# A 3x3 convolution on TensorE: five products per pair of output columns in place of six

## The chip, the cores and the metric
The kernel runs on one core of a Trainium2 chip. The metric is the device time of one execution in microseconds (us). All data is float32.

## What is computed
The input x has 8 images of 32 channels and 64 x 64 pixels. Two residual layers follow one another:

```python
x = x + _L0_conv_ref(_gn(x), ...)   # spectral layer: FFT, 32x32 low modes mixed per mode, inverse FFT, 1x1 convolution
x = x + _L1_conv_ref(_gn(x), ...)   # attention over 16 kernels per image, then a 3x3 convolution
```

`_gn` subtracts the mean and divides by the standard deviation of each channel of each image. In the second layer the channel means of an image give attention weights over 16 kernel sets, so each image gets its own 32 x 32 x 3 x 3 kernel (an inverse 3x3 FFT of the weighted sum, clipped), its own 3x3 convolution with zero padding, and a bias and a scale per channel. The change touches this last convolution alone:

```python
out = lax.conv_general_dilated(xr, kr, window_strides=(1, 1), padding=[(1, 1), (1, 1)], ..., feature_group_count=b)
```

## The kernel before
The stages before the convolution are matrix products with DFT matrices: forward over h (`f1`) and w (`f2`), the mixing per mode (`mix`), the 1x1 convolution (`fc`), inverse over h (`i1`) and w (`i2`). VectorE adds x to each half bank of `i2` (`add_x`), which gives the intermediate image `xa`; the eight images are handled in two groups of four (group 0: images 0 to 3; group 1: 4 to 7).

For the convolution, `xa` (in `y_buf`) holds for each image 128 partitions = 4 row phases j x 32 channels, and in each partition 16 row quadruples of 66 columns, padded with the image's mean at both ends. `xb` (in `w_buf`) is the same with the two halves of the partitions exchanged and shifted by a row; SyncE copies it with DMAs (L328, L329). A matmul takes 128 partitions (four row phases; the fourth weight block is zero) and gives 32 output channels for one of four output row phases. The four phases j are four matmuls on four 32-column strips of the array, and they run side by side. Here "a product" means these four matmuls, over 512 columns, for one set of weights. TensorE runs each float32 matmul as two instructions, so a product has 8 MATMUL records. `conv(b, half)` handles 8 of the 16 row quadruples x 64 columns = 512 columns, with the three horizontal taps kw = 0, 1, 2, each with its weights `cw[r][:, b, kw, :]`: 3 products, so 6 per image and 48 in all. ScalarE evicts half 0 and VectorE half 1 of each image into `ost` (in `bd_buf`) with the bias added (`out_copy`), and SyncE stores each image with four DMAs (L338).

The weights of a group come from a chain. `sum_rows(g)` sums the group's statistics on TensorE, VectorE and ScalarE take variance and standard deviation, `logits(g)`, ScalarE's exponentials and `spread(g)` give the attention weights, `aggregate(g)` (L938) sums the 16 kernel sets on TensorE, and `kernels(g)` on VectorE (L723 to L739) divides, clips, transposes, scales, copies the result into `cw[0]` (12 copies, L737) and sums it over the taps (`ksum_ready`). ScalarE makes the 12 copies into `cw[1]` (`weights(g)`, L504). `mean_through_kernels(g)` (L946) on TensorE waits for `ksum_ready`; VectorE's `bias_total(g)` and with it the evictions of the group wait for that.

The order on each engine is the order in which the code is written, and an engine executes it strictly. TensorE's steps of the chain for group 1 stand between the products of group 0: `conv(0, 1)`, `sum_rows(1)`, `conv(1, 0)`, `logits(1)`, `conv(1, 1)`, `spread(1)`, `conv(2, 0)`, `aggregate(1)`, `conv(2, 1)`, `conv(3, 0)`, `mean_through_kernels(1)`, `conv(3, 1)`, and from there the images 4 to 7 with nothing between them.

PSUM: three slots of two banks rotate over the stages and the images; `take_slot` waits for the readers of the slot's earlier user. GpSimd computes the inverse 3x3 FFT of the kernel sets (L380, L383) and is done long before the convolution.

## Time and profile before
| | us |
|---|---|
| median of 2 runs | 147.35 (145.3 and 149.41) |
| the profiled execution, its own time | 146.65 |
| its span, first to last instruction | 144.8 |
| TensorE busy | 128.0 (88%) |
| VectorE, ScalarE, GpSimd busy | 79.4, 65.0, 44.0 |
| first matmul of the convolution | at 94.0 |
| end of the convolution's last matmul group | at 140.3 |

The profile is one execution. "PE" is TensorE's matmuls, "PEld" its weight loads, DVE VectorE, ACT ScalarE, POOL GpSimd, SP SyncE. The busy share of PE counts overlapped matmuls, so the distance between starts says more than the mean length of a record. The chain of waits follows the last instruction back to what released it. The time outside the span is 146.65 - 144.8 = 1.85 us.

### The profile page before, as it was taken

The page shows a single profiled execution, that of the slowest core. Times are in us where ns is not written, and L with a number is a line of the kernel's source. Part 1 is how long each engine was busy: PE and PEld are TensorE (multiplying, and loading weights), DVE is VectorE, ACT ScalarE, POOL GpSimd, SP SyncE. Part 2 cuts the span into 40 slices and gives each one's busy share as a digit, 9 for nine tenths or more (in the row PEclk, how much of TensorE's full clock was granted, in tenths as well). Part 3 has the DMA queues.
Part 4 walks back from the last instruction along what each step waited for, and adds up shares of the span by engine and source line. Part 5 has one row for each costly group of instructions (what it writes and reads, how often), then busy time and mean ns, then how long its engine had stood idle before and what let it go on. Part 6 is the DMA issues. An engine that isn't in the chain of part 4 may idle for free.

```text
span 144.8 us, 4794 instructions
## 1 busy us (share of the span) xinstructions
PE 128.0 (88%) x2076; PEld 94.0 (65%) x2076; DVE 79.4 (55%) x198; ACT 65.0 (45%) x130; POOL 44.0 (30%) x40
## 2 busy tenths in 40 slices
PE   0799999989997579799999989997999999999970
PEld 0789989889997569799999878932235223332310
DVE  0088669799869515534388478995742842201220
ACT  0485647468963026433167732499620661011010
POOL 7980000049899999997000000000000000000000
PEclk9999999999999999999999999999999999999999
DMA  4999979999200277888716997394988018363384
GB/s 94 263 266 229 237 150 345 382 402 406 70 2 5 50 177 175 181 189 186 179 45 139 182 172 92 82 181 75 176 159 186 23 25 180 85 147 83 79 177 98
DMA packets 70372, 23.07 MB, mean 159 GB/s; under 512 B 67408, under 2 KB 67664, under 8 KB 70352
## 3 DMA queue, kind: packets, MB, share of 16 engines
q1 hardware_dynamic: 70352, 22.78, 67.9%
q8 instruction: 16, 0.26, 0.7%
q14 instruction: 4, 0.03, 0.1%
HBM read 14.38 MB, written 4.19 MB: 128 GB/s over the span
## 4 chain that ended last, share of the span: by engine, by line
PE 73%; DVE 7%; ACT 7%; issue 6%; DMA 3%; SPq 1%; DVEq 0%; ACTq 0%
PE slot L965 22%; PE slot L816 10%; PE slot L895 10%; PE slot L908 7%; PE slot L875 6%; PE slot L838 5%; PE slot L884 4%; DMA x_buf<-x 3%; ACT conv_w L504 2%; ACT q_buf L481 2%; DVE y_buf L650 2%; PE slot L842 2%; DVE conv_w L737 2%; PE aggp L938 1%; PE aggp L838 1%
## 5 line engine op out<-in xcount | busy, mean ns | idle before, releaser
L965 PE MATMUL slot<-w_buf,conv_w 128*32 128x512 f32 x192 | 42.3, 593 | 0.0
L965 PE MATMUL slot<-y_buf,conv_w 128*32 128x512 f32 x192 | 42.2, 593 | 0.0
L965 PEld LDWEIGHTS slot<-w_buf,conv_w 128*32 128x32 f32 x192 | 12.1, 109 | 22.1 <-issue 21.9
L816 PE MATMUL slot<-cst,x_buf 128*64 128x64 f32 x512 | 18.7, 236 | 5.0 <-DMA x_buf<-x 4.7
L816 PEld LDWEIGHTS slot<-cst,x_buf 128*64 128x64 f32 x512 | 17.9, 150 | 5.5 <-issue 5.2
L761 DVE TENSOR_SCALAR bd_buf<-slot,st 128x512 f32<-128x512 f32 x8 | 6.0, 748 | 19.9 <-PE slot L965 19.9
L908 PE MATMUL slot<-cst,t_buf 128*128 128x128 f32 x128 | 15.5, 278 | 0.8 <-issue 0.8
L908 PEld LDWEIGHTS slot<-cst,t_buf 128*128 128x128 f32 x128 | 14.7, 192 | 1.4 <-issue 1.2
L895 PE MATMUL slot<-cst,r_buf 128*64 128x128 f32 x256 | 14.6, 274 | 0.7 <-ACT r_buf L466 0.7
L895 PEld LDWEIGHTS slot<-cst,r_buf 128*64 128x64 f32 x256 | 13.9, 137 | 1.0 <-ACT r_buf L466 0.9
L557 DVE TENSOR_REDUCE row_sq<-q_buf 128x16 f32<-128x1024 f32 (+1 forms) x9 | 9.8, 1094 | 8.0 <-ACT q_buf L436 7.9
L481 ACT ACTIVATE q_buf<-y_buf 128x512 f32<-128x512 f32 x16 | 9.9, 622 | 7.8 <-DVE y_buf L650 7.8
L513 ACT ACTIVATE bd_buf<-slot,st 128x512 f32<-128x512 f32 x8 | 5.3, 681 | 17.5 <-PE slot L965 13.1
L650 DVE SCALAR_TENSOR_TENSOR y_buf<-slot,stat,x_buf 128x512 f32<-128x512 f32 x16 | 11.2, 747 | 2.4 <-PE slot L908 2.4
L965 PEld LDWEIGHTS slot<-y_buf,conv_w 128*32 128x32 f32 x192 | 10.6, 109 | 2.6 <-issue 2.6
L504 ACT ACTIVATE conv_w<-kern 32x96 f32<-32x96 f32 x24 | 6.7, 280 | 9.8 <-DVE kern L732 9.2
L640 DVE COPY t_buf<-slot 128x512 f32<-128x512 f32 x8 | 5.5, 692 | 8.2 <-PE slot L895 8.2
L362 POOL MEMSET x_buf<- 128x4096 f32 x1 | 3.5, 3517 | 20.5 <-DVE bd_buf L607 20.5
L436 ACT ACTIVATE q_buf<-x_buf 128x1024 f32<-128x1024 f32 (+1 forms) x9 | 8.5, 955 | 0.0
L472 ACT ACTIVATE t_buf<-slot 128x512 f32<-128x512 f32 x8 | 4.8, 594 | 8.2 <-PE slot L895 8.2
L884 PE MATMUL slot<-fc_diag,q_buf 128*128 128x128 f32 x64 | 7.4, 276 | 1.0 <-DVE q_buf L616 1.0
L884 PEld LDWEIGHTS slot<-fc_diag,q_buf 128*128 128x128 f32 x64 | 7.2, 192 | 1.1 <-issue 1.1
(117 smaller groups left out, 188.7 us busy)
## 6 DMA issues: line engine op xcount, KB each, us to landing
x_buf<-x SPq DMA_DIRECT2D x16, 256.0 KB, 4.5
w_buf<-w_modes SPq DMA_DIRECT2D x4, 1024.0 KB, 9.9
x_buf<-x SPq DMA_DIRECT2D x32, 128.0 KB, 3.2
w_buf<-y_buf SPq DMA_DIRECT2D x16, 256.0 KB, 5.6
out<-bd_buf SPq DMA_DIRECT2D x28, 128.0 KB, 2.8
t_buf<-dft_w SPq DMA_DIRECT2D x1, 1152.0 KB, 15.2
out<-bd_buf SPq DMA_DIRECT2D x8, 64.0 KB, 1.9
cst<-consts SPq DMA_DIRECT2D x1, 388.0 KB, 9.5
```

Source lines behind the costliest of these rows:

```text
L436: act.activation(sq, src, ACT.Square).then_inc(sq_ready, 1)
L481: act.activation(sq_trash[:, 512 * y:512 * y + 512].rearrange("p (u w) -> p u w", u=8), xa[:, 4 * g + 2 * y + x, 8 * half:8 * half + 8, 1: ...
L504: act.activation(conv_w[1][32 * j:32 * j + 32, 96 * (4 * g + i):96 * (4 * g + i) + 96], kt[32 * i:32 * i + 32, 96 * kh:96 * kh + 96], ACT. ...
L557: nc.vector.tensor_reduce(dst, sq, AX_X, ALU.add).then_inc(sq_used, 1)
L650: nc.vector.scalar_tensor_tensor(out=xa[:, b, us, 1:W + 1], in0=ps[:, :, y, :], scalar=mean1[:, b:b + 1], in1=xr[:, b, us, :], op0=ALU.sub ...
L816: last = pe.matmul(ps[64 * ri:64 * ri + 64, col:col + 64], x_part(k)[:, i, q, :], const("fwd_h")[:, 64 * ri:64 * ri + 64], start=True, sto ...
L838: last = pe.matmul(ps[:, col:col + 64], y_rows[:, b, f:f + 4, :].rearrange("w g c -> w (g c)"), const("fwd_w")[:, 0:64], start=True, stop= ...
L875: last = pe.matmul(ps[32 * nq:32 * nq + 32, col:col + 64], modes[:, ml, n, 32 * xx:32 * xx + 32], bd[ml][:, :, xx, n].rearrange("p g b r - ...
L884: last = pe.matmul(ps[:, 512 * half + 128 * bb:512 * half + 128 * bb + 128], mixed[:, 2 * k + half, 2 * bb:2 * bb + 2].rearrange("p b m g ...
L895: last = pe.matmul(ps[64 * ri:64 * ri + 64, 128 * i:128 * i + 128], r_modes[:, g, c0 + i].rearrange("p y n -> p (y n)"), const(matrix), st ...
L908: last = pe.matmul(ps[:, 128 * u:128 * u + 128], t_rows[:, g, x, h:h + 4, :].rearrange("p j c -> p (j c)"), const("inv_w"), start=True, st ...
L965: last = pe.matmul(ps[32 * j:32 * j + 32, 512 * half:512 * half + 512], cw[r][:, b, kw, :], src[:, b, u:u + 8, kw:kw + W], start=(kw == 0) ...
```

## The change
With P the padded row, an output pair at columns 2q and 2q + 1 is W0 P[2q] + W1 P[2q+1] + W2 P[2q+2] and W0 P[2q+1] + W1 P[2q+2] + W2 P[2q+3]. The change computes S[q] = P[2q+1] + P[2q+2] and the product W1 S[q] once for both. The even column then needs W0 P[2q] and (W2 - W1) P[2q+2] more, the odd one (W0 - W1) P[2q+1] and W2 P[2q+3]. Each of the five products covers all 16 row quadruples x 32 pairs = 512 columns, so an image takes 5 products of the same size in place of 6, and the whole batch 40 in place of 48.

What moves with it:
- GpSimd adds the column pairs: four operations of 128 x 1024 (two images each) that write `sa` into `x_buf` once `xa` is there (`s_ready`). SyncE copies the exchanged `sb_of` with 16 DMAs, in between those of `xb` and ahead of all stores.
- The matmuls of the four products of even and odd columns read `xa` and `xb` with a step of two columns (`col:col + W - 1:2`).
- The weights of an image are five blocks of 32 columns: W1, W0, W2 and the two differences. `kernels(g)` has one more VectorE operation (192 columns) in its chain, and the 12 copies on each of VectorE and ScalarE move 160 columns in place of 96. `pads(g)` has two more small operations.
- `conv(b, n)` has three steps: n = 0 is the shared product (1), n = 1 the even columns (2), n = 2 the odd ones (2), each into a bank of its own, and six banks rotate. The last step of image 7 is cut in two halves of 256 columns.
- ScalarE evicts the shared bank with the bias into `shared`; VectorE adds it to the even and the odd bank, two operations of 512 per image, and writes every other column of `ost`. The stores of the last image are issued by SyncE and ScalarE, two each per half.
- On VectorE `bias_total(0)` stands ahead of the last `add_x`, and `out_copy(0)` ahead of `variance(1)`. On ScalarE `out_copy(0)` stands ahead of `squares(7, 7)`.
- On TensorE the small steps of the chain stand between the new steps, as the last part of the diff shows.

```diff
+        shared = q_buf[:, 2560:3584].rearrange("p (s n) -> p s n", s=2)
...
-        cw = [t[:].rearrange("p (b k o) -> p b k o", b=B, k=3) for t in conv_w]
+        cw = [t[:].rearrange("p (b k o) -> p b k o", b=B, k=5) for t in conv_w]
+        sa = x_buf[:, 0:4096].rearrange("p (b u q) -> p b u q", b=B, u=UB)
+        sb_of = [t[:, 0:4 * (UB + 1) * 32].rearrange("p (b u q) -> p b u q", b=4, u=UB + 1) for t in (t_buf, r_buf)]
...
-        users += [("conv", b) for b in range(B)]
...
+        def conv_bank(b, n):
+
+            half, bank = divmod((3 * b + n) % 6, 2)
+            return slot[slot_of["i2", 5 + half]][:, 512 * bank:512 * bank + 512]
...
+        def store(eng, b, j, us):
+
+            eng.dma_start(out[b].rearrange("c (u j) w -> j c u w", j=4)[j, :, us],
+                          ost[32 * j:32 * j + 32, b % 2].rearrange("c (u w) -> c u w", w=W)[:, us]
+                          ).then_inc(stored[b % 2], 16)
...
+                if n in (3, 5, 7):
+                    for i in ((0, 2, 1, 3) if n == 3 else (4, 6) if n == 5 else (5, 7)):
+                        sp.wait_ge(s_ready, 2 * (i // 4) + i % 2 + 1)
+                        sp.dma_start(sb_of[i // 4][0:64, i % 4, 1:UB + 1], sa[64:128, i]).then_inc(sb_in[i], 16)
+                        sp.dma_start(sb_of[i // 4][64:128, i % 4, 0:UB], sa[0:64, i]).then_inc(sb_in[i], 16)
             for b in range(B):
-                sp.wait_ge(out_act, b + 1)
                 parts = 2 if b == B - 1 else 1
                 for n in range(parts):
-                    if n == parts - 1:
-                        sp.wait_ge(out_dve, b + 1)
-                    us = slice(UB // parts * n, UB // parts * (n + 1))
-                    for j in range(4):
-                        sp.dma_start(out[b].rearrange("c (u j) w -> j c u w", j=4)[j, :, us],
-                                     ost[32 * j:32 * j + 32, b % 2].rearrange("c (u w) -> c u w", w=W)[:, us]
-                                     ).then_inc(stored[b % 2], 16)
+                    sp.wait_ge(out_dve, 2 * b + 2 + n)
+                    for j in range(4 // parts):
+                        store(sp, b, j, slice(UB // parts * n, UB // parts * (n + 1)))
...
-                return tap[:, :, 3 * kh:3 * kh + 3, :].rearrange("p k t i -> p t k i")
+                return tap[:, :, kh:9:3, :].rearrange("p k t i -> p t k i")
...
+            for g in range(2):
+                for k in range(2):
+                    gp.wait_ge(xa_ready, 8 * g + (4 * k + 4 if g else 8))
+                    bs = slice(4 * g + k, 4 * g + k + 3, 2)
+                    nc.gpsimd.tensor_tensor(sa[:, bs], xa[:, bs, :, 1:W + 1:2], xa[:, bs, :, 2:W + 2:2],
+                                            ALU.add).then_inc(s_ready, 1)
...
+                kt = kern[:, 576:1056].rearrange("p (k h o) -> p k h o", k=5, h=3)
                 for i in range(4):
...
+                        act.activation(cw[1][32 * j:32 * j + 32, 4 * g + i], kt[32 * i:32 * i + 32, :, kh],
+                                       ACT.Copy).then_inc(w1_ready, 1)
 
             def out_copy(b):
-                act.wait_ge(conv_done, 2 * b + 1)
+                act.wait_ge(conv_done, 3 * b + 1)
                 if b % 4 == 0:
                     act.wait_ge(bias_ready, b // 4 + 1)
                 if b >= 2:
-                    act.wait_ge(stored[b % 2], 64 * (b // 2))
-                act.activation(ost[:, b % 2, 0:512], slot[slot_of["conv", b]][:, 0:512], ACT.Identity,
+                    act.wait_ge(out_dve, 2 * b - 2)
+                act.activation(shared[:, b % 2], conv_bank(b, 0), ACT.Identity,
...
+            out_copy(0)
             squares(7, 7)
...
+            for n in range(2):
+                act.wait_ge(out_dve, 2 * B + n)
+                for j in (2, 3):
+                    store(act, B - 1, j, slice(UB // 2 * n, UB // 2 * (n + 1)))
...
+                sets = kt.rearrange("p (k h o) -> p k h o", k=5, h=3)
...
+                chain(nc.vector.tensor_tensor(sets[:, 1, 1], sets[:, 1, 1], eye32, ALU.add))
+                nc.vector.tensor_tensor(sets[:, 3:5], sets[:, 0:3:2], sets[:, 1:2].broadcast_to([128, 2, 3, 32]),
+                                        ALU.subtract).then_inc(kern_ready, 1)
                 v.wait_ge(kern_ready, g + 1)
                 for i in range(4):
                     for kh in range(3):
-                        at = 96 * (4 * g + i)
-                        nc.vector.tensor_copy(conv_w[0][32 * kh:32 * kh + 32, at:at + 96],
-                                              kt[32 * i:32 * i + 32, 96 * kh:96 * kh + 96]).then_inc(w0_ready, 1)
-                nc.vector.tensor_reduce(ks, kt.rearrange("p (t o) -> p o t", t=9), AX_X, ALU.add).then_inc(ksum_ready, 1)
+                        nc.vector.tensor_copy(cw[0][32 * kh:32 * kh + 32, 4 * g + i],
+                                              sets[32 * i:32 * i + 32, :, kh]).then_inc(w0_ready, 1)
+                nc.vector.tensor_reduce(ks, kt[:, 0:288].rearrange("p (t o) -> p o t", t=9), AX_X, ALU.add).then_inc(ksum_ready, 1)
...
+                nc.vector.tensor_scalar(sb_of[g][0:64, :, 0], bcast(mean[0:64], 32), 2.0, None, ALU.mult)
+                nc.vector.tensor_scalar(sb_of[g][64:128, :, UB], bcast(mean[64:128], 32), 2.0, None,
+                                        ALU.mult).then_inc(pads_ready, 1)
...
-                v.wait_ge(conv_done, 2 * b + 2)
-                if b % 4 == 0:
-                    v.wait_ge(bias_ready, b // 4 + 1)
+                rows = ost[:, b % 2].rearrange("p (u q y) -> p u q y", u=UB, y=2)
+                common = shared[:, b % 2].rearrange("p (u q) -> p u q", u=UB)
+                v.wait_ge(out_act, b + 1)
                 if b >= 2:
                     v.wait_ge(stored[b % 2], 64 * (b // 2))
-                nc.vector.tensor_scalar(ost[:, b % 2, 512:1024], slot[slot_of["conv", b]][:, 512:1024],
-                                        g2["btot"][:, b // 4, b % 4:b % 4 + 1], None, ALU.add).then_inc(out_dve, 1)
+                for y in range(2):
+                    parts = 2 if (b, y) == (B - 1, 1) else 1
+                    for n in range(parts):
+                        us = slice(UB // parts * n, UB // parts * (n + 1))
+                        own = conv_bank(b, 1 + y + n).rearrange("p (u q) -> p u q", u=UB)
+                        v.wait_ge(conv_done, 3 * b + 2 + y + n)
+                        nc.vector.tensor_tensor(rows[:, us, :, y], own[:, us], common[:, us], ALU.add).then_inc(out_dve, 1)
...
+            bias_total(0)
             add_x(7)
             row_sums(1)
-            bias_total(0)
+            out_copy(0)
...
+            def conv(b, n, rows=slice(0, UB)):
+
+                g, i = divmod(b, 4)
+                u0, u1 = rows.start, rows.stop
+                if n == 0:
+                    if i == 0:
                         pe.wait_ge(w_zero, 2)
                         pe.wait_ge(pads_ready, g + 1)
                     pe.wait_ge(w0_ready, 3 * (b + 1))
                     pe.wait_ge(w1_ready, 3 * (b + 1))
+                    pe.wait_ge(s_ready, 2 * g + i % 2 + 1)
+                    pe.wait_ge(sb_in[b], 32)
+                if n == 1:
                     pe.wait_ge(xb_in[b], 32)
-                    take_slot(pe, ("conv", b))
-                ps = slot[slot_of["conv", b]]
-                u0 = 8 * half
-                for kw in range(3):
-                    for j, (r, src, u) in enumerate(((1, xb, u0), (0, xa, u0), (1, xa, u0), (0, xb, u0 + 1))):
-                        last = pe.matmul(ps[32 * j:32 * j + 32, 512 * half:512 * half + 512], cw[r][:, b, kw, :],
-                                         src[:, b, u:u + 8, kw:kw + W], start=(kw == 0), stop=(kw == 2))
+                if b < 2:
+                    pe.wait_ge(xa_ready, 2 * (6 + (3 * b + n) // 2))
+                elif n == 0:
+                    pe.wait_ge(out_act, b - 1)
+                else:
+                    pe.wait_ge(out_dve, 2 * (b - 2) + n)
+                if u0:
+                    pe.wait_ge(out_act, b)
+                ps = conv_bank(b, n + (u0 > 0))
+                terms = (((1, None),), ((0, 0), (4, 2)), ((3, 1), (2, 3)))[n]
+                for k, col in terms:
+                    for j, (r, shifted, u) in enumerate(((1, True, 0), (0, False, 0), (1, False, 0), (0, True, 1))):
+                        if col is None:
+                            src = sb_of[g][:, i, u + u0:u + u1] if shifted else sa[:, b, u0:u1]
+                        else:
+                            src = (xb if shifted else xa)[:, b, u + u0:u + u1, col:col + W - 1:2]
+                        last = pe.matmul(ps[32 * j:32 * j + 32, 32 * u0:32 * u1], cw[r][:, b, k, :], src,
+                                         start=(k == terms[0][0]), stop=(k == terms[-1][0]))
                 last.then_inc(conv_done, 1)
...
             conv(0, 0)
+            conv(0, 1)
             mean_through_kernels(0)
-            conv(0, 1)
+            conv(0, 2)
+            conv(1, 0)
+            conv(1, 1)
             sum_rows(1)
-            conv(1, 0)
+            conv(1, 2)
             logits(1)
-            conv(1, 1)
+            conv(2, 0)
+            conv(2, 1)
             spread(1)
-            conv(2, 0)
+            conv(2, 2)
             aggregate(1)
-            conv(2, 1)
             conv(3, 0)
+            conv(3, 1)
             mean_through_kernels(1)
-            conv(3, 1)
+            conv(3, 2)
             for b in range(4, B):
                 conv(b, 0)
                 conv(b, 1)
+                if b < B - 1:
+                    conv(b, 2)
+            conv(B - 1, 2, slice(0, UB // 2))
+            conv(B - 1, 2, slice(UB // 2, UB))
```

On TensorE, from `aggregate(1)` (L938) to `mean_through_kernels(1)` (L946). Before (w_buf is `xb`, y_buf is `xa`; each row or pair of rows is a run of matmuls of the convolution on L965):

```order
L938 MATMUL aggp<-taps,q_buf 128x289 x4
L965 MATMUL slot<-w_buf,conv_w 32x512
L965 MATMUL slot<-y_buf,conv_w 32x512 x2
...
L965 MATMUL slot<-w_buf,conv_w 32x512 x2
L965 MATMUL slot<-y_buf,conv_w 32x512 x2
L965 MATMUL slot<-w_buf,conv_w 32x512
L946 MATMUL small<-st,kern 32x4 x4
```

24 matmuls of 512 columns, six products, stand between the two. Now (L971 is the former L938, L979 the former L946, t_buf and x_buf hold the sums `sb_of` and `sa`):

```order
L971 MATMUL aggp<-taps,q_buf 128x289 x4
L1013 MATMUL slot<-t_buf,conv_w 32x512
L1013 MATMUL slot<-x_buf,conv_w 32x512 x2
L1013 MATMUL slot<-t_buf,conv_w 32x512
L1013 MATMUL slot<-w_buf,conv_w 32x512
L1013 MATMUL slot<-y_buf,conv_w 32x512 x2
L1013 MATMUL slot<-w_buf,conv_w 32x512 x2
L1013 MATMUL slot<-y_buf,conv_w 32x512 x2
L1013 MATMUL slot<-w_buf,conv_w 32x512
L979 MATMUL small<-st,kern 32x4 x4
```

12 matmuls, three products, are left between them. On VectorE, from the end of `kernels(0)` to `variance(1)`, now (L764 is the sum over the taps, L674 `add_x`, L780 `bias_total`, L795 `out_copy`, L693 the first of `variance`):

```order
L764 TENSOR_REDUCE kern<-kern 128x32
L674 SCALAR_TENSOR_TENSOR y_buf,st<-slot,stat,x_buf 128x8x64 x2
L780 TENSOR_TENSOR st<-st,small 128x4
L674 SCALAR_TENSOR_TENSOR y_buf,st<-slot,stat,x_buf 128x8x64 x2
L688 TENSOR_REDUCE st<-st 128x4
L795 TENSOR_TENSOR bd_buf<-slot,q_buf 128x512 x2
L693 TENSOR_REDUCE st<-small 128x8
```

`bias_total(0)` stood behind the row sums before, and `out_copy(0)` behind `pads(1)`.

## Rows read from the trace of the kernel before
**Rows 1.** The page's busy shares, and the granted clock of TensorE in its 40 slices
```profile
PE 128.0 (88%) x2076; PEld 94.0 (65%) x2076; DVE 79.4 (55%) x198; ACT 65.0 (45%) x130; POOL 44.0 (30%) x40
...
PEclk9999999999999999999999999999999999999999
```

**Rows 2.** A stage in the middle of the convolution; the first row names the columns
```profile
core 0: us, PE busy (x) PEld busy (x) DVE busy (x) ACT busy (x) POOL busy (x), PEclk, DMA share, GB/s
...
118.00:124.00 6.00, 6.00 (x60) 1.84 (x56) 0.75 (x1) 0.90 (x2) 0.00 (x0) 1.00 0.70 152
```

**Rows 3.** Chain that ended last, second half of the convolution: start us, length us, what
```profile
109.11 2.16 PE aggp L938 x8
...
111.30 0.18 DVE st L723
...
113.06 0.20 DVE kern L732
...
116.07 0.67 DVE kern L739
...
116.78 0.25 PE small L946 x8
117.03 23.25 PE slot L965 x214
...
140.31 0.75 DVE bd_buf L761
```

**Rows 4.** Groups by form: busy us, mean ns, then the idle time before and its releaser
```profile
L504 ACT ACTIVATE conv_w<-kern 32x96 f32<-32x96 f32 x24 | 6.7, 280 | 9.8 <-DVE kern L732 9.2
...
L761 DVE TENSOR_SCALAR bd_buf<-slot,st 128x512 f32<-128x512 f32 x8 | 6.0, 748 | 19.9 <-PE slot L965 19.9
...
L380 POOL TENSOR_TENSOR bd_buf<-t_buf 128x384 f32<-128x384 f32 x4 | 5.2, 1303 | 0.9 <-PE slot L875 0.6
...
L737 DVE COPY conv_w<-kern 32x96 f32<-32x96 f32 x24 | 4.8, 201 | 0.8
...
L472 ACT ACTIVATE t_buf<-slot 128x512 f32<-128x512 f32 x8 | 4.8, 594 | 8.2 <-PE slot L895 8.2
...
L634 DVE COPY r_buf<-slot 128x256 f32<-128x256 f32 x8 | 4.3, 609 | 4.4 <-PE slot L884 4.4
...
L728 DVE SCALAR_TENSOR_TENSOR kern<-kern,scale_in 128x288 f32<-128x288 f32 x2 | 0.9, 458 | 0.1
...
L747 DVE COPY w_buf<-st 64x256 f32<-64x256 f32 x2 | 0.6, 276 | 0.0
...
L732 DVE TENSOR_TENSOR kern<-kern,cst 128x32 f32<-128x32 f32 x2 | 0.4, 193 | 0.1
```

**Rows 5.** Timeline at the first products: start us, length us, engine, line, idle before
```profile
92.78 3.63 ACT L504 ACTIVATE conv_w<-kern 32x96 f32<-32x96 f32 x12 [1.87 <-DVE kern L732]
...
94.01 0.11 PEld L965 LDWEIGHTS slot<-w_buf,conv_w 128*32 128x32 f32 x1
...
96.16 0.74 DVE L650 SCALAR_TENSOR_TENSOR y_buf<-slot,stat,x_buf 128x512 f32<-128x512 f32 x1
...
100.39 0.37 PE L919 MATMUL small<-st,cst 128*128 128x16 f32 x2 [0.94 <-ACT q_buf L481]
```

**Rows 6.** The chain at the frequency mixing, where the moving operand comes in pairs
```profile
36.58 2.15 PE slot L875 x124
```

**Rows 7.** Windows with TensorE idle; columns as in Rows 2
```profile
2.00:4.00 2.00, 0.00 (x0) 0.00 (x0) 0.00 (x0) 0.00 (x0) 2.00 (x1) 1.00 0.89 208
...
48.00:50.00 2.00, 0.42 (x28) 0.25 (x18) 1.23 (x4) 0.00 (x0) 1.83 (x3) 1.00 0.11 26
```

**Rows 8.** SyncE's store issues: ns min/median/max, first and last start
```profile
L338 SPq DMA_DIRECT2D out<-bd_buf x36: 362/629/1022, 104.9 to 142.5; - x36
```

**Rows 9.** Timeline of the last add_x of group 0 and an xb copy
```profile
77.98 0.74 DVE L650 SCALAR_TENSOR_TENSOR y_buf<-slot,stat,x_buf 128x512 f32<-128x512 f32 x1
...
84.06 1.28 SPq L329 DMA_DIRECT2D w_buf<-y_buf  x1
```

31 lines of the change are left out of this document (10 added, 21 removed).

## The prediction
> **What bounds the kernel now.** I read the page first: TensorE is busy for 128 of 144.8 us and the clock row is at the top in all 40 slices [rows 1]. Then the windows of the convolution: in a stage of 6 us TensorE works for 6.00, VectorE for 0.75, ScalarE for 0.90, GpSimd not at all [rows 2]. Then the chain of waits, to see whether the end hangs on TensorE or on a store: it ends with 23.25 us of the convolution's matmuls without a gap, one eviction, and the last stores [rows 3]. So the convolution is bound by TensorE, and a product less is worth its full length as long as TensorE is not held up by something else. The 214 records are those that the trace kept of 27 products (three of image 3, 24 of images 4 to 7): 23.25 / 27 = **0.861 us per product**.
>
> Between 94 and 117 us, where the weights of group 1 are made, TensorE is also full but for two places: 0.94 us before `sum_rows(1)`, which waits for ScalarE's squares [rows 5], and a little before `mean_through_kernels(1)`. There `aggregate(1)` ends at 109.11 + 2.16 = 111.27, six products follow (5.17), and the mean starts at 116.78 [rows 3]: 5.51 - 5.17 = 0.34 us idle. This is the place to watch.
>
> **The change part by part.**
>
> *Eight products less:* 48 become 40, of the same 512 columns: 8 x 0.861 = **-6.89 us** of TensorE time. This rests on the step of two columns of the moving operand being free. No row has exactly that. From below it is free. From above: the mixing's moving operand comes in pairs of adjacent words with long hops between them, two columns for each piece fetched, and its 124 records of 64 columns take 2.15 us, 17.3 ns each [rows 6]. The convolution needs 0.861 / 8 = 108 ns for 512 columns, so 13.5 ns for 64. The ratio 1.28 is an upper bound for pairs, since small matmuls also pay for their issue. I take 1.0. The Trainium skill ("SBUF — State Buffer", the passage on cachelines) says that accesses keep full bandwidth if at least two of them hit the same 16-byte line; a step of 8 bytes does. By that rule this term stays as it is.
>
> *The mean loses its cover.* In the new order three products stand between `aggregate(1)` and `mean_through_kernels(1)`, where six stood. The VectorE work between them does not shrink; it grows. The added subtraction of 192 columns: 32 columns take 193 ns and 288 take 458 [rows 4], so some 0.36 us in between, with its gap 0.4. The 12 copies of 160 columns in place of 96: 96 take 201 ns and a copy of 256 takes 276 [rows 4], 0.47 ns per column, 64 x 0.47 = 30 ns, times 12 = 0.36. VectorE's sum over the taps ends at 116.07 + 0.67 = 116.74 and the mean starts right behind it at 116.78 [rows 3], so the 5.51 us from the end of `aggregate(1)` are VectorE's already. They become 5.51 + 0.4 + 0.36 = 6.27. TensorE has 3 x 0.861 = 2.58 us to do and idles 3.69, against 0.34: **+3.35 us**. All products behind the mean wait with it, since TensorE keeps its order. From below this could be +2.6 (both additions free), from above +4.2 (copies in proportion to their columns, 134 ns more each).
>
> *The first product starts later.* Its weights need the subtraction (0.4) and three longer copies on ScalarE. 96 columns take 280 ns and 512 take 594 [rows 4], 0.75 ns per column, 48 ns each, 0.15 together. TensorE starts at 94.01 now, after the third copy (92.78 + 3 x 0.30) [rows 5]; with 0.05 for the two additional small pads ahead, **+0.6 us**.
>
> *Group 0's statistics hand-over.* `conv(0, 2)` writes into the bank that `add_x(6)` reads. VectorE's sum over the taps ends 0.9 us later than before, and `add_x(6)` (now starting at 96.16 [rows 5], 1.4 us for its two parts) is over at 98.5. TensorE comes out of the third product and the mean at 97.55, so it idles 0.95 us. Before, it idled 0.94 at `sum_rows(1)`; that wait is now covered, because five more products stand ahead of it and the squares end at about 102. Net **0**. `bias_total(0)` in front of `add_x(7)` costs nothing more: the mean it waits for is done at 97.6, before `add_x(6)` ends. Without that order it would have cost the wait. The remaining chain to `spread(1)` is ready within 0.1 us of when TensorE gets there: **+0.1**.
>
> *GpSimd and SyncE.* The pair sums have as nearest row a strided 384-column addition of 1303 ns [rows 4], 3.4 ns per column, 3.5 us per operation. Group 0's image data is ready at 78.7 and SyncE is busy with `xb` up to 85.3 [rows 9]; both sums are done by 85.7. SyncE then issues eight DMAs of the stores' size, 0.63 us each as a store takes [rows 8], over by 91; at 1.28 us each, as an `xb` copy takes [rows 9], the pair that the first product needs is still issued by 88. If this cover were gone, each us of delay would be one of the end. Group 1's sums and copies have until 120 us. The stores come behind these copies on SyncE, at about 108, and VectorE needs the first of them landed only for image 2 at 119. Cost 0.
>
> *Evictions.* ScalarE does one of 512 per image, VectorE two additions, each 748 ns like the present one [rows 4], at worst 1.22 us if writing every other column costs what the scattered write of 256 columns in 609 ns does (2.38 ns per column) [rows 4]. Per image 1.5 to 2.4 us beside TensorE's 4.3. `out_copy(1)` then stands ahead of `kernels(1)` on VectorE from 108.9, over by 111.4 at worst, while `aggregate(1)` ends near 112. Cost 0.
>
> *The tail.* Now the last product ends at 140.28, the eviction takes 0.75, and four stores follow, the last issued at 142.5 [rows 3, 8], 2.2 us after the product. The last addition is half as long (-0.3), and each of two engines issues two stores behind it, where SyncE issued four of some 0.45 us: **-1.0 us** (0 to -1.4).
>
> Sum: -6.89 + 3.35 + 0.6 + 0.1 - 1.0 = **-3.84 us**. Against the profiled execution's own 146.65 this gives **142.8 us**; its span goes from 144.8 to 141.0. The median of the two runs is 147.35, 0.7 above the profiled one, with 4 us between the two; I keep 142.8. A change of 2% is about what can be told from none here: 2.9 us.
>
> **The rivals.**
>
> 1. *The clock falls in the new gap.* 3.7 us is longer than the idle time in any row here but the start's. Against it: the granted clock is 1.00 (2.4 GHz) with TensorE idle for most of 48 to 50 us, and already from 2 to 4 us, when it had done nothing [rows 7]. If it fell to 1.2 GHz, each product would take 0.861 us more until it rose. At least the two products right behind the mean pay (+1.7), at most all 22 of them (+19); taking two to four, +1.7 to +3.4: about **145.3 us**. The Trainium skill ("TensorE: Matmul & The Clock Gate", HAM oscillation) warns of just such gaps; by that rule the time is this rival's. The trace here neither shows a drop nor a gap this long.
>
> 2. *The step of two columns is not free (slower).* 32 of the 40 products read with it, and about 28 of them lie where nothing absorbs the extra. The gain of 3.84 is gone at 0.14 us more for each (16%); the kernel is slower by over 2% from 0.24 us (28%), which is the bound from the mixing. At a factor of 1.4 it is 28 x 0.34 = 9.6 us: **152.4 us**; at 2, 167. Against it speaks only that the mixing with its hops stays below 1.28.
>
> 3. *The mean is not the bound.* If the additions are free or `kernels(1)` starts earlier because the chain is ready ahead of TensorE, the gap is nearer 2.6 and the tail gives its 1.4: **140.8 us**. For it: both additions were sized from rows of other shapes. Against it: three products of cover are missing whatever they cost.
>
> 4. *A transfer or a bank is late* (`sb_in` of image 0, stores behind the copies, or GpSimd slowing VectorE while it sums pairs beside `kernels(0)`): 1 to 3 us, **144.8 us**.
>
> **The numbers.** The forecast has 60% (own range 141.4 to 144.3). Rival 1 has 13%, rival 2 12%, rival 3 7%, rival 4 8%. The predicted time is 142.8. The range runs from 139.8, which takes in rival 3 and the spread of single runs, to 147.2, which takes in rivals 1 and 4 and the mild half of rival 2. Faster by over 2%: 0.53 of the forecast, 0.04 of rival 1, 0.07, 0.01 of rival 4, and none of rival 2: 0.65. Slower by over 2%: 0.08 of rival 2, 0.01 each of rivals 1 and 4: 0.10. Within 2%: 0.25.
>
> **What would show each step.** Windows of images 4 to 7 with TensorE full and 4.3 us from one image to the next (two records of a strided matmul no further apart than those of the shared product) show the first term right; 5 us or more shows rival 2. `mean_through_kernels(1)` with VectorE's sum over the taps as releaser and 3.7 us idle before it shows the second; a gap under 2 us shows it wrong. A granted clock under 1.00 behind it is rival 1. The first product at 94.6 shows the third term; the last product ending at 137.4 with the end 3.5 us later shows the tail. The prediction is wrong if the pair sums' DMAs release the first product, or if TensorE waits for evictions between images 4 and 7.

## The result

The changed kernel takes **150.09 us** (median of 11 runs, 148.38 to 156.47), the kernel before 146.73 (10 runs, 145.3 to 149.41). The ratio is 1.021, with a 95% interval from 1.016 to 1.026. I had forecast 142.8 us and 65% for faster: it is slower, by 3.1 us, where 3.8 less was forecast (that it is slower by more than 2% the interval does not settle). The profiled execution is one of the longer ones: 150.81 us, span 149.0, mean granted clock 0.972; six other runs had 0.984 to 0.988 and took 148.4 to 150.4. Ratios here leave out the executions that took over 1.5% more than the fastest of their kernel, among them those in which the clock was lower over long stretches (0.96 and less, some 6 us more).

The page of the changed kernel, shares and slices, to be held against [rows 1]:

```profile
PE 126.0 (85%) x2028; PEld 93.5 (63%) x2028; DVE 90.5 (61%) x213; ACT 66.9 (45%) x130; POOL 52.5 (35%) x44
PE   0889996999997479899999799659999539999980
...
PEclk9999999999999999999999999999999965999998
```

TensorE's row has a hole in slices 32 and 33, and the clock row has one too. The end of the chain of waits shows what stands there:

```profile
121.10 0.65 DVE kern L764
...
121.80 0.29 PE small L979 x8
122.08 22.81 PE slot L1013 x181
...
144.92 0.43 DVE bd_buf L795
```

In [rows 3] the last stretch of matmuls took 23.25 us for 27 products. Now 22 products take 22.81. At 0.861 each they should take 18.9.

TensorE's timeline (start, duration, engine, line, idle before and what ended it in brackets) gives the marks by which the two traces can be laid beside each other:

```profile
88.62 2.12 PE L971 MATMUL aggp<-taps,q_buf 128*128 128x289 f32 x8
95.49 0.59 PE L1013 MATMUL slot<-t_buf,conv_w 128*32 128x512 f32 x1 [1.18 <-DVE conv_w L762]
98.92 0.24 PE L979 MATMUL small<-st,kern 128*32 128x4 f32 x8 [0.47 <-DVE kern L764]
112.37 2.22 PE L971 MATMUL aggp<-taps,q_buf 128*128 128x289 f32 x8
121.80 0.29 PE L979 MATMUL small<-st,kern 128*32 128x4 f32 x8 [4.35 <-DVE kern L764]
```

The same marks of the kernel before: `aggregate(0)` at 88.39, the first product at 94.01, `mean_through_kernels(0)` at 96.61, `aggregate(1)` at 109.04, `mean_through_kernels(1)` at 116.78, the last eviction at 140.31, the end at 144.8. Differences of these marks are a far sharper measure than the total, because everything ahead of `aggregate(0)` is the same code in all kernels here and yet moves: two profiles of one and the same kernel (e1 and e10 below) have this mark 3.1 us apart, at 87.25 and 90.39, and differ by 0.01 us between it and the last eviction.

The kernels by these marks, us; "stage" is from `aggregate(0)` to the start of the last eviction:

| | ahead | to first product | to mean(0) | to aggregate(1) | to mean(1) | to last eviction | stage | tail |
|---|---|---|---|---|---|---|---|---|
| before | 88.39 | 5.62 | 2.60 | 12.43 | 7.74 | 23.53 | 51.92 | 4.49 |
| changed | 88.62 | 6.87 | 3.43 | 13.45 | 9.43 | 23.12 | **56.30** | 4.08 |
| the forecast's difference | 0 | +0.6 | 0 | +0.1 | +0.77 | -4.31 | -2.84 | -1.0 |
| the measured difference | +0.23 | +1.25 | +0.83 | +1.02 | +1.69 | -0.41 | +4.38 | -0.41 |
| e2 filler | 87.83 | 6.86 | 3.42 | 13.48 | 9.46 | 20.55 | 53.77 | 4.10 |
| e3 unit step | 87.73 | 6.86 | 3.42 | 12.98 | 9.42 | 21.39 | 54.07 | 4.20 |
| e5 one run | 87.31 | 6.86 | 2.71 | 13.34 | 8.52 | 23.17 | 54.60 | 4.09 |
| e6 GpSimd later | 88.18 | 6.18 | 3.44 | 13.48 | 9.42 | 22.87 | 55.39 | 4.13 |
| e9 all together | 87.52 | 6.19 | 2.74 | 13.47 | 11.39 | 14.60 | **48.39** | 4.09 |
| e12 the same, unit step | 88.35 | 6.18 | 2.58 | 13.00 | 10.93 | 13.86 | 46.55 | 4.90 |

(In e9 and e12 the mean of group 1 stands three products later, which moves 3 products from one column to the next.) Every column came out worse than forecast. The largest miss, 3.9 us, is in the last stretch, where the saving of five of the eight products should have shown.

The windows there, two us each (busy time by engine with the number of records, granted clock, DMA share):

```profile
118.00:120.00 2.00, 0.00 (x0) 0.00 (x0) 1.81 (x7) 1.85 (x7) 0.00 (x0) 1.00 0.01 3
120.00:122.00 2.00, 0.20 (x12) 0.20 (x16) 1.62 (x5) 1.90 (x6) 0.00 (x0) 0.58 0.00 0
122.00:124.00 2.00, 2.00 (x20) 0.48 (x16) 1.96 (x4) 0.57 (x1) 0.00 (x0) 0.50 0.00 0
124.00:126.00 2.00, 2.00 (x12) 0.38 (x8) 0.39 (x1) 0.00 (x0) 0.00 (x0) 0.50 0.50 116
126.00:128.00 2.00, 2.00 (x16) 0.50 (x12) 0.30 (x1) 0.68 (x1) 0.00 (x0) 0.71 0.61 137
128.00:130.00 2.00, 2.00 (x24) 0.60 (x20) 0.69 (x1) 0.00 (x1) 0.00 (x0) 1.00 0.92 192
```

TensorE has been idle since 117.45 (121.80 less 4.35) when the granted clock goes from 1.00 to 0.50, the lower of its levels (1.2 GHz). It stays there for over 5 us of full work: 2 us hold 12 to 20 records, and 24 once it is back. That is rival 1. And the products themselves have two speeds (a product is two instructions for each of its four matmuls; "a half" is one of the two, on all four strips):

```profile
130.38 0.66 PE L1013 MATMUL slot<-y_buf,conv_w 128*32 128x512 f32 x2
130.83 0.60 PE L1013 MATMUL slot<-r_buf,conv_w 128*32 128x512 f32 x2
131.25 0.60 PE L1013 MATMUL slot<-r_buf,conv_w 128*32 128x512 f32 x2
131.68 0.63 PE L1013 MATMUL slot<-w_buf,conv_w 128*32 128x512 f32 x2
132.15 0.64 PE L1013 MATMUL slot<-w_buf,conv_w 128*32 128x512 f32 x2
132.62 0.64 PE L1013 MATMUL slot<-w_buf,conv_w 128*32 128x512 f32 x2
```

A half of the shared product, which reads `sa` and `sb_of` (`x_buf`, `r_buf`) in unit steps, is followed by the next after 0.42 to 0.43 us, as before. A half of a product that reads every second column (`w_buf`, `y_buf`) is followed after some 0.465 (0.47 in these rows): 0.93 us per product against 0.861.

### The profile page after: what moved, and what is told of

Same layout as the page of the kernel before. It is cut to its first block, busy times and chain, and to the rows that moved or that the text cites. A ratio compares the mean times of both kernels' runs of the same rounds, so it can differ in the third digit from the quotient of the medians.

```text
span 149.0 us, 4735 instructions
## 1 busy us (share of the span) xinstructions
PE 126.0 (85%) x2028; PEld 93.5 (63%) x2028; DVE 90.5 (61%) x213; ACT 66.9 (45%) x130; POOL 52.5 (35%) x44
## 4 chain that ended last, share of the span: by engine, by line
PE 71%; DVE 15%; issue 6%; DMA 2%; ACT 2%; SPq 1%; DVEq 0%; ACTq 0%
PE slot L1013 23%; PE slot L928 10%; PE slot L849 9%; PE slot L908 6%; PE slot L941 6%; PE slot L871 5%; DVE conv_w L762 5%; PE slot L917 4%; DVE y_buf L674 3%; DMA x_buf<-x 2%; PE slot L875 2%; PE aggp L971 1%; PE aggp L871 1%; PE small L871 1%; DVE kern L752 1%
## 5 line engine op out<-in xcount | busy, mean ns | idle before, releaser
L1013 PE MATMUL slot<-w_buf,conv_w 128*32 128x512 f32 (+1 forms) x136 | 33.7, 627 | 1.1 <-DVE y_buf L674 1.1
L1013 PE MATMUL slot<-y_buf,conv_w 128*32 128x512 f32 (+1 forms) x136 | 33.7, 628 | 0.0
L795 DVE TENSOR_TENSOR bd_buf<-slot,q_buf 128x512 f32<-128x512 f32 (+1 forms) x17 | 10.9, 658 | 15.7 <-PE slot L1013 14.8
L1013 PEld LDWEIGHTS slot<-w_buf,conv_w 128*32 128x32 f32 x136 | 8.5, 114 | 18.4 <-issue 16.8
L438 POOL TENSOR_TENSOR x_buf<-y_buf 128x1024 f32<-128x1024 f32 x4 | 7.7, 1938 | 27.7 <-DVE y_buf L674 27.7
L533 ACT ACTIVATE q_buf<-slot,st 128x512 f32<-128x512 f32 x8 | 5.4, 682 | 16.5 <-PE slot L1013 16.5
L674 DVE SCALAR_TENSOR_TENSOR y_buf<-slot,stat,x_buf 128x512 f32<-128x512 f32 x16 | 11.3, 749 | 2.4 <-PE slot L941 2.4
L524 ACT ACTIVATE conv_w<-kern 32x160 f32<-32x160 f32 x24 | 8.0, 334 | 10.4 <-DVE kern L757 9.8
L1013 PE MATMUL slot<-x_buf,conv_w 128*32 128x512 f32 x32 | 9.2, 654 | 0.0
L1013 PEld LDWEIGHTS slot<-y_buf,conv_w 128*32 128x32 f32 x136 | 7.9, 114 | 1.2 <-issue 1.2
```

Source lines behind the costliest of these rows:

```text
L524: act.activation(cw[1][32 * j:32 * j + 32, 4 * g + i], kt[32 * i:32 * i + 32, :, kh], ACT.Copy).then_inc(w1_ready, 1)
L674: nc.vector.scalar_tensor_tensor(out=xa[:, b, us, 1:W + 1], in0=ps[:, :, y, :], scalar=mean1[:, b:b + 1], in1=xr[:, b, us, :], op0=ALU.sub ...
L795: nc.vector.tensor_tensor(rows[:, us, :, y], own[:, us], common[:, us], ALU.add).then_inc(out_dve, 1)
L1013: last = pe.matmul(ps[32 * j:32 * j + 32, 32 * u0:32 * u1], cw[r][:, b, k, :], src, start=(k == terms[0][0]), stop=(k == terms[-1][0]))
```

## The experiments

The theory after this comparison had five parts: (A) the gap before `mean_through_kernels(1)` and (B) the clock that falls in it; (C) 0.07 us for each of the 32 products at a step of two; (D) copies of the weights at 310 ns where 231 was forecast; and (F) VectorE slowed by GpSimd's pair sums in front of the first product. Against them stood rivals that put the time elsewhere, named in each expectation.

**e1: the mean of group 1 three products later.** TensorE then has six products of cover, as before; the two evictions of image 2 are put ahead of or into the weights of group 1, so that no bank is late.

```
# TensorE
             conv(3, 1)
-            mean_through_kernels(1)
             conv(3, 2)
 ...
                     conv(b, 2)
+                if b == 4:
+                    mean_through_kernels(1)
# ScalarE: out_copy(2) ahead of weights(1)
# VectorE: out_copy(2) behind the first three copies of kernels(1), not behind all
```

> Theory A (the time lost is mainly the gap before mean_through_kernels(1) and the half clock behind it): with the mean behind conv(4, 2), and out_copy(2) of both engines ahead of most of the weight copies, TensorE has eight products between aggregate(1) and the mean. The gap of 4.8 us and the 2.3 us that three products took more at the granted clock of 0.50 go: about 150.1 - 7 = 143 us, granted clock 1.00 throughout, a ratio to the kernel before of 0.97 to 0.98. Theory B (TensorE would only wait elsewhere, at the bank or the weights of image 4 or 5): the gap moves to conv(4, 0), conv(4, 1) or conv(5, 0) and at least 3 us of it stay: 146 us or more. Theory C (the strided products are the loss): 148 us or more.

Four runs from 143.49 to 150.83 us, too far apart for an interval; the profiled one took 143.93, with the clock at 1.00 in the windows where it was 0.50. **e10** is the same kernel again, for an interval:

> The same kernel as e1_reorder, for an interval: the mean of group 1 stands behind three more products, everything else as in the changed kernel. Theory (the gap of some 4.8 us and the clock that falls in it are worth 4.8 + 2 us, less what the store ring takes back): 143.7 us, ratio 0.982 against the kernel before. Rival (the two lower times of e1_reorder were chance): 147 us, ratio 1.00.

Ratio 0.991 (0.987 to 0.996), 145.63 us median of 12 runs: 1.3 us less than before, not the 2.7 that the two lower runs of e1 had shown. The marks tell why: the stage takes 50.27 us in the one and 50.26 in the other, but `aggregate(0)` starts at 87.25 and at 90.39. So taking away the gap, and the clock's fall with it, gives at least 6.0 us of the stage (56.30 to 50.27): A and B hold together. What now ends last is something new. VectorE's waits in e10 (what it waited for, us in total, times, longest):

```profile
DVE bd_buf L798 <- DMA out<-bd_buf: 8.5, 3, 3.8
```

The eviction waits for the landing of a store of two images earlier: `ost` has two places, and each landing takes 2.8 to 2.9 us behind four issues. In e9, where this wait is gone, `aggregate(1)` to the last eviction takes 25.99 us with a tail of 4.09; in e1 it takes 26.49 and 4.6. So the ring costs 1.0 us in e1 (31.07 us from `aggregate(1)` to the end against 30.08, though e9 has shorter copies too), and in e7, which differs from e9 behind this mark in the ring alone, 1.5 us (31.57).

**e2: the gap filled.** Five products whose result is thrown away keep TensorE busy while VectorE makes the weights; all else is as in the changed kernel.

```
             conv(3, 1)
+            pe.wait_ge(kern_ready, 2)
+            for _ in range(5):
+                for j in range(4):
+                    pe.matmul(aggp[32 * j:32 * j + 32, 0:512], cw[1][:, 0, 0, :], sa[:, 0], start=True, stop=True)
             mean_through_kernels(1)
```

> The changed kernel with five products more, whose results nobody reads, in a free bank in the gap before mean_through_kernels(1); all else is the same, so VectorE's chain still sets when the mean starts. Theory A1 (the clock falls because TensorE is idle in the gap): the granted clock stays 1.00 and conv(3, 2) and conv(4, 0) take 2.7 us in place of 5.1: 2.3 to 2.5 us less than the changed kernel, about 147.7 us, though 5 x 0.86 us of work were added. Theory A2 (the clock falls for another reason, such as the work before it): it falls again, and the time stays at 150 us. If the filler outlasts the chain, up to 0.5 us is added in either case.

147.62 us median, ratio 1.012 (1.005 to 1.019). The gap is as long as it was (9.46 us against 9.43 to the mean), but what follows takes 20.55 us instead of 23.12. The end of this kernel's chain, to be held against the changed kernel's above:

```profile
121.05 0.24 PE small L979 x8
121.30 20.28 PE slot L1013 x166
141.60 0.43 DVE bd_buf L795
```

The window behind the mean, at 0.50 in the changed kernel:

```profile
122.00:124.00 2.00, 2.00 (x24) 0.64 (x20) 1.91 (x4) 0.00 (x0) 0.00 (x0) 1.00 0.05 13
```

**B is worth 2.57 us** in the profiled execution of the changed kernel (mean clock 0.972). In a usual one it is less: six of the other eleven have 0.984 to 0.988, and the ratios of the two kernels, 1.021 and 1.012, are 1.4 us apart. That separates B from A, since here TensorE waits just as long for VectorE and only the clock differs.

**e4 and e11: the kernel before, with a gap.** The mean of group 1 is moved forward in the kernel with six products, one product group earlier (e4) or two (e11), so that nothing of the changed convolution is involved.

```
             aggregate(1)
+            mean_through_kernels(1)      # e11
             conv(2, 1)
+            mean_through_kernels(1)      # e4
             conv(3, 0)
-            mean_through_kernels(1)
             conv(3, 1)
```

> The kernel before with one step moved: mean_through_kernels(1) stands behind conv(2, 1) in place of behind conv(3, 0), so three products in place of six cover VectorE's chain. Theory A (gap and clock are worth what the trace of the change says, and need nothing of the pair sums): an idle time of 5.51 - 2.58 = 2.9 us before the mean in place of 0.34, 2.6 us lost. If the clock falls too, two to three products at half of it cost 1.7 to 2.6 us more: 149.3 to 152 us; if it does not fall at 2.9 us idle, 149.3 us and a granted clock of 1.00. Theory C: no loss over 1 us, 147.5 us.

148.71 us, ratio 1.017 (1.013 to 1.021). The idle row in TensorE's timeline:

```profile
115.91 0.25 PE L946 MATMUL small<-st,kern 128*32 128x4 f32 x8 [2.78 <-DVE kern L739]
```

The window behind it:

```profile
116.00:118.00 2.00, 2.00 (x28) 0.86 (x32) 0.58 (x2) 0.75 (x2) 0.00 (x0) 1.00 0.03 8
```

The stage grows by 2.69 us (51.92 to 54.61), almost all of it the gap's difference (2.78 - 0.23 = 2.55): the clock stays at 1.00.

> The kernel before with the mean of group 1 directly behind the aggregate, so all six products stand behind it: TensorE idles about 5.5 us there with the six-product algorithm and unit steps. It asks if the clock falls in a gap of this length whatever the products are. Theory (the fall is a matter of the idle time): 5.2 us more from the gap and 2 us more from the clock, granted clock about 0.5 for some 4 us behind the mean: 153.6 to 154 us, ratio 1.048. Rival (the fall needs the strided products of the changed kernel): clock 1.00 throughout, 151.6 us, ratio 1.035.

154.6 us, ratio 1.057 (1.051 to 1.064), above both expectations. With twice the gap the clock falls. The idle row, then the windows behind it:

```profile
116.62 0.29 PE L946 MATMUL small<-st,kern 128*32 128x4 f32 x8 [5.50 <-DVE kern L739]
```

```profile
116.00:118.00 2.00, 1.38 (x16) 0.51 (x20) 0.56 (x1) 1.41 (x4) 0.00 (x0) 0.50 0.00 0
118.00:120.00 2.00, 2.00 (x12) 0.39 (x8) 0.00 (x0) 0.00 (x0) 0.00 (x0) 0.50 0.03 8
```

From the mean to the last eviction it takes 31.65 us; 23.53 and six products of 0.861 would be 28.70. So the fall costs 2.95 us here, with six products and unit steps: it does not need the strided operand.

**e3: unit steps.** The products other than the shared one read 32 adjacent columns in place of every second one: as many columns, of other pixels.

```
-                            src = (xb if shifted else xa)[:, b, u + u0:u + u1, col:col + W - 1:2]
+                            src = (xb if shifted else xa)[:, b, u + u0:u + u1, col:col + W // 2]
```

> The changed kernel with the four even and odd products reading 32 adjacent columns in place of every second one, so the convolution's result is another; the number, size and order of all matmuls are the same. If the step of two columns is what makes a product 0.93 us long, the product falls to 0.86 us as the shared product's, 0.47 us between the halves becomes 0.43, and the time falls by up to 32 x 0.07 = 2.2 us less what the gap before the mean absorbs (2 products' worth there, 0.15): about 148 us. If it is the bank change or the mixed sources, the product stays at 0.93 us and the time at 150 us.

148.99 us median, ratio 1.010 (1.005 to 1.015). The stage is 2.23 us shorter; 32 x 0.07 = 2.2. The stretch between the mean and the end is disturbed by the clock in both kernels, and not by the same amount (in e3 the clock is back at 1.00 sooner), so the edit was repeated on the kernel without a gap (e12, below).

**e8: every fourth column**, 16 of them read twice in a row, to keep 512 per matmul.

```
+                            src = (xb if shifted else xa)[:, b, u + u0:u + u1, col:col + W - 3:4].unsqueeze(1).broadcast_to([128, 2, u1 - u0, W // 4])
```

> The changed kernel with the even and odd products reading every fourth column of each row (16 of them, each row read twice over), so the convolution's result is another; 512 columns per matmul still. With one word of 16 bytes used, theory H (the cost grows with the bytes stepped over): a product takes clearly more than the 0.93 us of step two; if it doubles, 32 x 0.8 = 26 us more, some 172 us. Theory I (any step costs the same once the words aren't adjacent): 0.93 us and 149.5 us.

172.71 us (one run). The timeline has both kinds of product beside each other:

```profile
141.65 1.09 PE L1013 MATMUL slot<-w_buf,conv_w 128*32 128x512 f32 x1
142.52 0.61 PE L1013 MATMUL slot<-r_buf,conv_w 128*32 128x512 f32 x1
...
143.40 1.07 PE L1013 MATMUL slot<-w_buf,conv_w 128*32 128x512 f32 x1
144.29 1.09 PE L1013 MATMUL slot<-y_buf,conv_w 128*32 128x512 f32 x2
```

A strided half takes 0.87 to 0.89 us (141.65 to 142.52, 143.40 to 144.29) where a half in unit steps takes 0.43: at a step of four the matmul runs at half speed. At a step of two it loses 8%. (e8 also reads each row twice and in runs of 16 columns where e3 has 32; no run separates that from the step.)

**e5: each copy of weights one run of 160.** The weights are laid out so that a copy takes 160 adjacent columns, where the changed kernel's copy takes five runs of 32 (`sets[32 * i:32 * i + 32, :, kh]`).

```
-                sets = kt.rearrange("p (k h o) -> p k h o", k=5, h=3)
+                sets = kt.rearrange("p (h k o) -> p k h o", k=5, h=3)
+                runs = kt.rearrange("p (h n) -> p h n", h=3)
 ...
-                        nc.vector.tensor_copy(cw[0][32 * kh:32 * kh + 32, 4 * g + i],
-                                              sets[32 * i:32 * i + 32, :, kh]).then_inc(w0_ready, 1)
+                        nc.vector.tensor_copy(conv_w[0][32 * kh:32 * kh + 32, at:at + 160],
+                                              runs[32 * i:32 * i + 32, kh]).then_inc(w0_ready, 1)
```

> The changed kernel with the five weight blocks of a kernel row side by side, so each of the 24 copies on VectorE reads and writes one run of 160 columns in place of five runs of 32. Theory D (the copy lost VectorE's double rate by its shape): a copy takes 201 + 64 x 0.47 = 231 ns in place of 310, the chain from aggregate(1) to the mean is 12 x 0.08 = 0.95 us shorter and the first product starts 0.24 us earlier: 1.2 us less in all, and less time at half clock, about 147.5 to 148.3 us against 149.5. Theory E (160 columns cost 310 ns in any shape): no change, 149.5 us.

147.35 us median, ratio 1.002 (0.997 to 1.007). The twelve copies of group 1 in VectorE's timeline, in the changed kernel and then here:

```profile
117.01 4.06 DVE L762 COPY conv_w<-kern 32x160 f32<-32x160 f32 x12
```

```profile
114.86 3.16 DVE L765 COPY conv_w<-kern 32x160 f32<-32x160 f32 x12
```

0.90 us less for group 1 (**D**), and the mean comes 0.91 earlier: 8.52 us behind `aggregate(1)` instead of 9.43. The edit also lays out the scaling and the sum over the taps anew; both keep their length for group 1 (0.47 and 0.65 us). The mean of group 0 no longer waits, and the stretch ahead of it falls from 3.43 us to 2.71. The first product does not come the expected 0.24 us earlier (6.86 us in both). VectorE's third copy comes 0.22 us sooner behind the start of the copies, but ScalarE's third, which the weights need too, does not: its copies take 334 ns in both kernels, and in both the first product starts some 0.3 us behind the third of them. The idle row is now at an edge:

```profile
118.74 0.29 PE L983 MATMUL small<-st,kern 128*32 128x4 f32 x8 [3.43 <-DVE kern L767]
```

The profiled execution has the fall. Two of the ten runs kept a mean clock of 1.000 and took 145.96 and 145.53 us; seven had 0.972 to 0.988 and took 146.70 to 148.76. With a gap of about this length the clock falls in some executions and not in others, to judge by these means.

**e6: GpSimd's pair sums of group 1 begin after the weights of group 0** instead of beside them.

```
                     gp.wait_ge(xa_ready, 8 * g + (4 * k + 4 if g else 8))
+                    if g and k == 0:
+                        gp.wait_ge(kern_ready, 1)
```

> The changed kernel with GpSimd's pair sum for images 4 and 6 waiting until kernels(0) has made its weights. Theory F (two VectorE operations with two SBUF inputs each, 1.14 us in place of 0.46 and 0.97 in place of 0.16, are held up by GpSimd's pair sums): the scaling of kernels(0) takes 0.46 us again and the first product starts 0.68 us earlier, 0.7 us less, 148.8 us; the 0.97 us one stays, since that sum isn't moved. Theory G (these are chance): no change of either. The copies behind it might now be the ones held up, and the gain be lost: then a copy takes over 0.31 us while GpSimd works.

Four runs from 148.37 to 155.26 us (median 151.71), ratio 1.019 (1.011 to 1.026): the total can't tell it from the changed kernel. The marks can: the first product comes 0.69 us earlier (6.87 to 6.18), with 0.49 us idle before it instead of 1.18, since one instruction has its old length back. In the changed kernel, and the same instruction here:

```profile
91.23 1.93 POOL L438 TENSOR_TENSOR x_buf<-y_buf 128x1024 f32<-128x1024 f32 x1 [8.35 <-DVE y_buf L674]
92.33 1.14 DVE L752 SCALAR_TENSOR_TENSOR kern<-kern,scale_in 128x288 f32<-128x288 f32 x1
```

```profile
91.89 0.46 DVE L754 SCALAR_TENSOR_TENSOR kern<-kern,scale_in 128x288 f32<-128x288 f32 x1
93.00 4.07 DVE L764 COPY conv_w<-kern 32x160 f32<-32x160 f32 x12
```

**F holds**: 0.68 us. The copies, which now lie beside GpSimd, stay at 310 ns.

**e7: e1, e5 and e6 together.**

> The reordered kernel (mean behind conv(4, 2), out_copy(2) ahead of the weight copies) with both of the above: one run per weight copy and the pair sum later. The reordered one took 143.7 us. With TensorE full between images, only what comes ahead of the first product counts still: 0.7 + 0.24 us. About 142.7 us, ratio 0.972 to 0.980 against the kernel before. If the stores of two images before hold up the evictions, 143.7 us remain.

145.08 us median, ratio 0.990 (0.986 to 0.994): no better than e1's edit alone (0.991). Two rows of the start of the convolution say why:

```profile
92.50 4.79 DVE L770 COPY conv_w<-kern 32x160 f32<-32x160 f32 x12
92.61 1.92 POOL L440 TENSOR_TENSOR x_buf<-y_buf 128x1024 f32<-128x1024 f32 x1 [10.69 <-DVE kern L762]
95.11 0.59 PE L1021 MATMUL slot<-t_buf,conv_w 128*32 128x512 f32 x1 [1.72 <-DVE conv_w L770]
```

The window row of the copies alone shows what makes the 4.79 us (columns: VectorE's busy time with the number of records, clock, DMA share, GB/s):

```profile
92.80:94.60 1.80, 1.80 (x1) 1.00 0.65 147
```

A single copy fills these 1.80 us. It is the second of the twelve; it takes 1.86 us and ends 0.10 us behind GpSimd's sum (92.61 + 1.92 = 94.53). The other eleven take 234 ns each, as without GpSimd. The five-run copies of e6 did not mind the sum. And the end hangs on the two places of the store ring, as in e1 (three waits, 8.3 us).

**e9: e7 with both mended.** GpSimd waits for the sum over the taps of group 0, and the store ring has four places.

```
                     if g and k == 0:
-                        gp.wait_ge(kern_ready, 1)
+                        gp.wait_ge(ksum_ready, 1)
 ...
-        ost = bd_buf[:, 0:2048].rearrange("p (s n) -> p s n", s=2)
+        ost = bd_buf[:].rearrange("p (s n) -> p s n", s=4)
```

> All of e7_all (145.1 us) with two further edits: GpSimd's first pair sum of group 1 waits for the sum over the taps of group 0 instead of for the finished weights, and the staging of the stores is four images deep instead of two. In e7_all the twelve copies of group 0 beside GpSimd took 4.8 us where the twelve of group 1 take 2.8, the first product started at 95.11 with 1.72 us idle before it, and the end hung on a store: the last eviction waited for the landing of an earlier one. Theory (both waits are on the path): the copies get back to some 0.24 us each, the first product starts 1.0 to 1.5 us earlier, and the end follows the last product directly, 0.5 to 1 us earlier: 142.5 to 143.2 us, ratio 0.975. Rival A (the head start is absorbed further on by the statistics hand-over, as TensorE then waits longer for VectorE's additions of x): only the tail gains, 144.3 us, ratio 0.984. Rival B (stores four deep collide with loads or the last stores are bound by the queue): 145 us, no change to e7_all.

**141.85 us** median (141.4 to 142.11, 6 runs), ratio 0.970 (0.966 to 0.974). The twelve copies take 3.16 us again, and the first product has 0.50 us idle before it; the last evictions wait for products, no longer for stores. The start in the timeline:

```profile
92.35 3.16 DVE L770 COPY conv_w<-kern 32x160 f32<-32x160 f32 x12
93.71 0.59 PE L1021 MATMUL slot<-t_buf,conv_w 128*32 128x512 f32 x1 [0.50 <-DVE conv_w L770]
```

VectorE's waits for the evictions:

```profile
DVE bd_buf L804 <- PE slot L1021: 7.8, 7, 2.1
```

**e12: e9 with unit steps**, the edit of e3.

> e9_best with the moving operand of the products other than the shared one read at a step of one column instead of two (the same number of columns, so these products are of the wrong pixels; it is for the time). Theory (a step of two costs 0.07 us per product, and in e9_best nothing hides it): 32 x 0.07 = 2.2 us less than e9_best, of which the products ahead of the mean of group 1 may hide some: 1.7 to 2.2 us less. Rival (the step costs nothing and the longer spacing of the records is of the profile only): as e9_best.

140.90 us median, ratio 0.965 (0.960 to 0.970): 0.95 us less than e9, little more than half of the lower number that the theory gave. By the marks the stage is 1.84 us shorter (48.39 to 46.55), which agrees with 32 x 0.07 less what the waits for VectorE absorb. But the tail is longer, 4.90 us against 4.09. The last matmul stretches of both chains, e9 first:

```profile
122.60 13.29 PE slot L1021 x125
```

```profile
122.34 12.54 PE slot L1021 x125
```

15 products of which 12 are strided: 0.75 / 12 = 0.063 us each. So **C holds at 0.06 to 0.07 us**. The rows of SyncE's last five store issues tell where the rest went, e9 first:

```profile
133.97 3.35 SPq L307 DMA_DIRECT2D out<-bd_buf  x5
```

```profile
133.89 3.47 SPq L307 DMA_DIRECT2D out<-bd_buf  x5
```

They end at 137.32 and 137.36, though the last eviction starts 1.01 us earlier in e12 (134.90 against 135.91). In e12 SyncE issues one store after the other without a pause from 133.2 us on; in e9 it stands still for 0.8 us before the last image's stores. From its last issue to the end it takes about as long in both (2.7 and 2.4 us). So the longer tail lies in the issues, by the trace; no run tests it.

## Why the prediction was wrong

Three steps failed. The step of two columns was taken as free (factor 1.0) and costs 1.08. The fall of the clock in the gap was left out of the sum, as a rival, and cost 2.57 us in the profile. And VectorE's chain was sized too short, in its copies and in what stands beside GpSimd. The mechanism of the main cost, the mean that loses its cover, was right, and so were the signs of the terms in the sum. Term by term, against the measured difference of each stretch:

- **"Eight products less: -6.89; I take 1.0" for the step of two.** This failed in its size. But 32 of 40 take 0.93 us, not 0.861: +2.2 us, of which the two products that stand in the mean's gap hide 0.14. My two bounds were 1 and 1.28; the truth is 1.08. The rule of the Trainium skill ("SBUF — State Buffer", the passage on cachelines) that I cited made it free, since a step of 8 bytes has two hits in each 16-byte line. The measurement decides: the large step agrees with it (every fourth column, one hit per line, twice the time in e8), the 8% does not follow from it. The same passage says that each access that crosses to a new line pays a penalty, without a size, and I had left that half out. Rival 2 was this mechanism, and it alone (28 x 0.07 = 2.0) stays below the 3.84 that it had to eat up.
- **"The mean loses its cover: +3.35."** The mechanism was right, the size short by 0.9 us. From the end of `aggregate(1)` to the mean it takes 7.2 us where I had 6.27. The subtraction was right (0.36 us with a gap of 0.03). The copies were not: 310 ns each, where I had scaled 201 to 231 by a slope between two copies of other shapes. 12 x 0.079 = 0.95, and e5 gives it back. The upper bound of 134 ns more for each copy would have held, but the +4.2 that I gave for it is a slip: 12 x 134 ns in place of 0.36 us makes it +4.6. The Trainium skill ("VectorE: DVE Perf Modes", Mode 2×_2P) says that a copy within SBUF reads two halves of its pattern at once, split along its outermost dimension, if that dimension is even, or odd and equal for source and destination. The trace records the changed kernel's copy as 5 x 32 columns read and 160 written, so it is neither; in e5 both are 160. The 310 and 234 ns agree with that, but no run took an even number of runs, so the cause is argued, not shown.
- **Rival 1, the clock, 13%.** It came true: +2.57 us in the profile (e2). My argument against it was that the clock was at 1.00 with TensorE idle from 48 to 50 us and from 2 to 4 [rows 7]. Neither row bears that out. The idle time at 48 us is 1.58 us, less than half of the gap that I had just worked out to be 3.7, and even 2.78 us (e4) left the clock at 1.00. The 1.00 at the start is no reading at all: the clock record of that trace begins at 8.93 us, and the view shows 1.00 where it has none. One form of matmul in that kernel, between 4 and 8 us and between 10 and 14:

```profile
L816 PE MATMUL slot<-cst,x_buf 128*64 128x64 f32 x62 | 3.6, 315 | 4.7 <-DMA x_buf<-x 4.7
L816 PE MATMUL slot<-cst,x_buf 128*64 128x64 f32 x96 | 3.2, 223 | 0.0
```

Behind the first 4.7 us without work TensorE was slow (315 ns against 223; a us holds 24 or 25 records from 5.7 to 7.7 us, and 34 and 41 from 9.7 to 11.7), which fits the lower clock. So the rows spoke for the rival, not against it. The rule of the Trainium skill ("TensorE: Matmul & The Clock Gate", HAM oscillation) that warns of such gaps agrees with this case's traces (the clock fell with 4.35 us idle), and the price in my working (1.7 to 3.4 us) held. The rival should have had more than half of the chance as soon as the gap was sized.
- **The first product: +0.6.** It came 1.25 us later. The miss of 0.65 is VectorE beside GpSimd (e6: 0.69), of which I had made a lump in rival 4 (8%, 1 to 3 us) without asking which instructions lie beside the pair sums. The sums took 1.94 us each, not 3.5. The Trainium skill ("GPSIMD Engine Reference", the specifications) says that the two engines share their way to SBUF, and that VectorE's instructions with two operands in SBUF or in a two-port mode contend. The traces agree: 1.14 us in place of 0.46 for one with two operands, 1.86 in place of 0.23 for one of the one-run copies (e7), nothing for the five-run ones. In both cases VectorE's instruction ends 0.1 to 0.3 us behind GpSimd's sum, as if it had been held up until then.
- **Group 0's hand-over: 0, and +0.1.** Together +1.85 us by the marks: 12 of these products are strided (0.8), and the mean of group 0 waits for the longer copies, which costs 0.72 (e5, where it does not wait, takes 2.71 for that stretch instead of 3.43). I had cancelled the new wait of `conv(0, 2)` (1.09 us in the trace, 0.95 forecast) against the old one at `sum_rows(1)` (0.94); 0.15 was left. That leaves some 0.2. The share of the step is an estimate: unit steps give back 0.47 us up to `aggregate(1)` (12.98 in e3, 13.00 in e12, against 12.43 before), where ten strided products should make 0.7.
- **Evictions, SyncE, the pair sums' DMAs: 0.** Right. In the changed kernel no product waits for a store or for `sb_in`, and VectorE's strided writes take 0.69 us per 512 columns, not the 1.22 of my worst case. But the cover was the slow kernel itself: with the gap gone, the store ring held up the end by 1.0 us in e1 and 1.5 in e7.
- **The tail: -1.0.** It is -0.41. The issues of the last image's stores did become shorter, but the stores take longer to land: medians of 2.2 us (SyncE's) and 2.5 (ScalarE's) where SyncE's took 1.9 before.
- **Rival 3, 140.8.** Its terms do not give that number: with both additions free (-0.76) and the tail at -1.4, it is 142.8 - 0.76 - 0.4 = 141.6. The range is not touched by it.

The errors add up: 2.1 (step) + 0.95 (copies of group 1) + 2.57 (clock) + 0.68 (GpSimd) + 0.72 (mean of group 0) + 0.15 (the wait of `conv(0, 2)`) + 0.6 (tail) = 7.8 us. The measured difference (+4.0 in stage and tail) is 7.8 us above the forecast -3.84; that the two agree to a tenth is partly luck, since the shares are good to some 0.2 us each. With all but the step put right, e9's stage and tail are 3.93 us shorter than before. That it is the forecast's number is chance: the step costs 1.84 there (e12), and the gap that I had counted at 3.35 is gone.

What stays open: why a copy of five runs takes 310 ns, why a step of two costs 8%, and why the last stores take longer to land.

## What to carry to other kernels

When a change takes work away from the engine that sets the end, look at what its work was covering: the gap that opens is to be sized from rows of the same shape, and where it is as long as those in which the clock fell here (3.4 us and more), that price belongs in the sum, not among the rivals. Ask of every new operand whose step, shape of copy or neighbour on GpSimd changes. Before a row is called as a witness, ask if the trace has a record there at all, and if its stretch is as long as the one in question. To compare two profiles, take distances between marks inside the stage and not the total, and put the order of the work right before judging the arithmetic: with the order mended, five products beat six (e9, ratio 0.970).

## What the runs showed of the hardware

- Granted clock with TensorE idle in the convolution, profiled executions: unchanged with 2.56 us (e8) and 2.78 us (e4), 0.50 with 3.43 us (e5), 4.33 (e6), 4.35 (the changed kernel), 4.48 (e3) and 5.50 (e11). By the mean clock the other 11 executions of the changed kernel had a fall too (0.988 at most, where the profiled executions without one have 0.991 or more), and two of e5's ten had none. The fall cost 2.6 us (the changed kernel) and 2.95 us (e11).
- The moment of the fall does not follow from the length of the gap: by the windows it came 2.1 us behind TensorE's last matmul in e5, 2.9 in the changed kernel and 4.7 in e11, and in e3 5.3 us behind it, 0.8 us after TensorE had resumed work.
- Half a product (one of the two instructions of each of four fp32 matmuls of 512 columns, side by side) takes 0.465 us if its moving operand has a step of two columns, where it takes 0.43 in unit steps, and 0.87 to 0.89 with a step of four in runs of 16.
- VectorE: a copy of 32 x 160 fp32 in five runs takes 310 ns, in one run 234; one such one-run copy took 1.86 us beside a GpSimd addition of 1.92 us (e7). An addition of 512 columns that writes every second one takes 0.69 us, no more than the eviction in unit steps before (0.75 [rows 4]).
- An addition on VectorE of two operands in SBUF, 4 columns wide, takes 0.97 us instead of 0.16 where GpSimd is adding at the time (off the path there); a scaling of 288 columns by a second operand 1.14 instead of 0.46. With GpSimd's sum moved away the second takes 0.46 again (e6).
